# Second norm's rows on ScalarE, with reordered sums and products, in a two-layer attention and feed-forward kernel

### What does this kernel compute?

```python
# attention over the heads of each row, 16 x 16 scores a row
Q = (x @ Wq.T).reshape(b, length, N_HEADS, D_K).swapaxes(-2, -1)
K = (context @ Wk.T).reshape(b, length, N_HEADS, D_K).swapaxes(-2, -1)
V = (context @ Wv.T).reshape(b, length, N_HEADS, D_K).swapaxes(-2, -1)
attn = softmax(einsum('blih,bljh->blij', Q, K) / sqrt(D_K))
valued = einsum('blij,bljh->blih', attn, V)
...
x = x + tanh(g_xattn[0]) * L0_xattn(layernorm(x), ctx_1024, Wq, Wk, Wv, Wo)
# shared expert plus one of 8 experts, picked by argmax(xf @ Wg), for xf = layernorm(x)
x = x + tanh(g_ffn[0]) * L0_ffn(layernorm(x), w1s, w2s, w3s, W1, W2, W3, Wg)
...
```

### What was edited?

ScalarE computes the second norm's rows as `x * rstd + (-mean * rstd)`, in three activations (negated mean, its product with the root, the rows), each of which counts `xn2_ready` up, so that its waits go by threes; VectorE's `normal_rows` goes. The mean's activation stands ahead of the softmax's Exp, the other two behind it. A small Exp of a constant stands between, ahead of the wait for VectorE's shift. On TensorE `out_rows` moves behind the second half of the up products, and `queries` behind the second norm's transposes. On VectorE `add_attended` moves ahead of the second `mult`, `guarded_first` ahead of the moments and `guarded` behind the exponentials' sums; the sums of the values' products stand alone (`value_sums`), ahead of the reciprocal, and `add_shared` ahead of `attended`.

```diff
--- before.py
+++ after.py
@@ -472,7 +472,7 @@
 
             def keep_rows(n):
 
-                sp.wait_ge(s["xn2_ready"], n + 1)
+                sp.wait_ge(s["xn2_ready"], 3 * n + 3)
                 sp.dma_start(xs[n * P:(n + 1) * P, :], XH[:, n % 2, :]).then_inc(xh_out[n % 2], 16)
 
             for t in range(3, T):
@@ -629,7 +629,7 @@
                             first_root(t0)
                         if hf == 0 and isinstance(n, int) and n == T - 1:
                             second_root(T - 2)
-                            gp.wait_ge(s["xn2_ready"], T - 1)
+                            gp.wait_ge(s["xn2_ready"], 3 * (T - 1))
 
             sweep_a(gp, step)
             second_root(T - 1)
@@ -806,7 +806,7 @@
 
             def normal_rows(t3):
 
-                pe.wait_ge(s["xn2_ready"], num(t3) + 1)
+                pe.wait_ge(s["xn2_ready"], 3 * num(t3) + 3)
                 flip(PB[3], XH[:, t3[1], :], s["x2T_done"])
 
             def gate(t3):
@@ -818,9 +818,10 @@
                 t0, t3, t4 = of(0), of(3), of(4)
                 if t3 is not None:
                     attended(t3)
-                    out_rows(t3)
                 if t4 is not None:
                     up_half(t4, 1)
+                if t3 is not None:
+                    out_rows(t3)
                 if t0 is not None and first(t0, 1):
                     warm(PB[0], 8)
                     pe.wait_ge(exact, 6)
@@ -837,14 +838,14 @@
                         pe.wait_ge(s["kv_sb"], n)
                     product(PB[4][:, :], lambda k: CTX[:, t0[1], k, :], lambda k: WKV0[:, k, :], KD,
                             s["kv_done"])
-                    if not first(t0, 1):
-                        queries(t0)
                     if first(t0, 2) and not first(t0, 1):
                         pair_products()
                 if t4 is not None:
                     down_rows(t4)
                 if t3 is not None:
                     normal_rows(t3)
+                if t0 is not None and not first(t0, 1):
+                    queries(t0)
                 if t3 is not None:
                     gate(t3)
                     up_half(t3, 0)
@@ -1237,6 +1238,30 @@
                 act.activation(AT[:, :, :].rearrange("p k t -> p (k t)"), PB[3][:, 0:D], ACT.Copy)\
                     .then_inc(s["aT_sb"], 1)
 
+            def less_mean(t3):
+
+                n3 = num(t3)
+                act.wait_ge(s["ln2_agg"], n3 + 1)
+                if not first(t3, 1):
+                    act.wait_ge(s["xn2_ready"], 3 * n3)
+                act.activation(MV[:, 0, 0:1], MV[:, 1, 0:1], ACT.Identity, scale=-1.0).then_inc(s["xn2_ready"], 1)
+
+            def scaled_rows(t3):
+
+                n3 = num(t3)
+                act.wait_ge(s["ln2_rstd"], n3 + 1)
+                act.wait_ge(s["xn2_ready"], 3 * n3 + 1)
+                act.activation(MV[:, 0, 1:2], MV[:, 0, 0:1], ACT.Identity, scale=MV[:, 1, 3:4])\
+                    .then_inc(s["xn2_ready"], 1)
+                if not first(t3, 2):
+                    act.wait_ge(s["x2T_done"], n3 - 1)
+                    act.wait_ge(xh_out[t3[1]], 16 * t3[0])
+                act.wait_ge(s["xn2_ready"], 3 * n3 + 2)
+                if not isinstance(n3, int):
+                    act.sem_inc(held, 1)
+                act.activation(XH[:, t3[1], :], X[:, n3, :], ACT.Identity, scale=MV[:, 1, 3:4],
+                               bias=MV[:, 0, 1:2]).then_inc(s["xn2_ready"], 1)
+
             def normal_rows(t3):
                 act.wait_ge(s["x2T_done"], num(t3) + 1)
                 act.activation(X2T[:, t3[1], :, :].rearrange("p k t -> p (k t)"), PB[3][:, 0:D], ACT.Copy)\
@@ -1287,6 +1312,9 @@
                         act.activation(TG[:, :], GATE[:, :], ACT.Tanh).then_inc(tanh_s, 1)
                     elif first(t0, 2):
                         pair_products()
+                if t3 is not None:
+                    less_mean(t3)
+                    act.activation(MV[:, 0, 2:3], MHALF[:, :], ACT.Exp)
                 if t1 is not None:
                     n1 = num(t1)
                     act.wait_ge(s["shifted"], n1 + 1)
@@ -1297,8 +1325,8 @@
                     act.activation(PR[:, t1[1], :], SC[:, :], ACT.Exp, scale=ROW1[:, t1[1], 3:4])\
                         .then_inc(s["exp_done"], 1)
                 if t3 is not None:
+                    scaled_rows(t3)
                     normal_rows(t3)
-                if t3 is not None:
                     logits(t3)
                 if t0 is not None and first(t0, 2) and not first(t0, 1):
                     fold_up()
@@ -1325,11 +1353,15 @@
                 gelu(a, 0)
                 attended(b)
                 gelu(a, 1)
+                less_mean(b)
+                scaled_rows(b)
                 normal_rows(b)
                 logits(b)
                 gelu(b, 0)
                 attended(c)
                 gelu(b, 1)
+                less_mean(c)
+                scaled_rows(c)
                 normal_rows(c)
                 logits(c)
                 gelu(c, 0)
@@ -1602,6 +1634,8 @@
 
             def moments(t, r, nm):
 
+                if not first(t, 1):
+                    dve.wait_ge(s["xn2_ready"], 3 * num(t))
                 hold(s[nm + "_stats"], num(t) + 1)
                 dve.bn_aggr(MV[:, r, 0:2], ST[:, r, :]).then_inc(s[nm + "_agg"], 1)
 
@@ -1642,37 +1676,30 @@
                 dve.tensor_reduce(SM[:, 1, :], PR[:, t2[1], :].rearrange("p (i j) -> p i j", i=DK),
                                   AX.X, ALU.add).then_inc(s["sums"], 1)
 
-            def normal_rows(t3):
-
-                n3 = num(t3)
-                dve.wait_ge(s["ln2_rstd"], n3 + 1)
-                if not first(t3, 2):
-                    dve.wait_ge(s["x2T_done"], n3 - 1)
-                    dve.wait_ge(xh_out[t3[1]], 16 * t3[0])
-                dve.tensor_scalar(XH[:, t3[1], :], X[:, n3, :], MV[:, 1, 0:1], MV[:, 1, 3:4],
-                                  ALU.subtract, ALU.mult).then_inc(s["xn2_ready"], 1)
-
             def shares(t2):
 
                 dve.wait_ge(s["sums"], num(t2) + 1)
                 dve.reciprocal(RI[:, :], SM[:, 1, :]).then_inc(s["recip"], 1)
 
+            AOV = AOP.rearrange("p (i h) -> p i h", i=DK)
+
+            def value_sums(t2, hf):
+
+                H2 = NH // 2
+                dve.wait_ge(s["av_half"], 2 * num(t2) + hf + 1)
+                dve.tensor_reduce(
+                    AOV[:, :, hf * H2:(hf + 1) * H2],
+                    PRODV[:, :].rearrange("p (f i h j) -> p f i h j", f=2, i=DK, h=H2)
+                    [:, hf, :, :, 0:DK // 2], AX.X, ALU.add).then_inc(s["av_read"], 1)
+
             def attended(t2):
 
                 n2 = num(t2)
-                aov = AOP.rearrange("p (i h) -> p i h", i=DK)
-                H2 = NH // 2
-                for hf in range(2):
-                    dve.wait_ge(s["av_half"], 2 * n2 + hf + 1)
-                    dve.tensor_reduce(
-                        aov[:, :, hf * H2:(hf + 1) * H2],
-                        PRODV[:, :].rearrange("p (f i h j) -> p f i h j", f=2, i=DK, h=H2)
-                        [:, hf, :, :, 0:DK // 2], AX.X, ALU.add).then_inc(s["av_read"], 1)
                 dve.wait_ge(s["av_read"], 2 * n2 + 2)
                 dve.wait_ge(s["recip"], n2 + 1)
                 if not first(t2, 1):
                     dve.wait_ge(s["aT_done"], n2)
-                dve.tensor_tensor(AO[:, :].rearrange("p (i h) -> p i h", i=DK), aov,
+                dve.tensor_tensor(AO[:, :].rearrange("p (i h) -> p i h", i=DK), AOV,
                                   spread(RI[:, :].rearrange("p (i o) -> p i o", o=1), 2, NH),
                                   ALU.mult).then_inc(s["a_ready"], 1)
 
@@ -1691,32 +1718,34 @@
                     mult(t4, 0)
                 if t1 is not None:
                     score_sums(t1)
+                if t3 is not None:
+                    add_attended(t3)
                 if t4 is not None:
                     mult(t4, 1)
-                if t3 is not None:
-                    add_attended(t3)
                 if t3 is not None:
                     hold(s["x1_ready"], num(t3) + 1)
                     stats(t3, 1, "ln2")
                 if t1 is not None:
                     row_max(t1)
+                if t0 is not None:
+                    guarded_first(t0)
                 if t3 is not None:
                     moments(t3, 1, "ln2")
                 if t1 is not None:
                     shift(t1)
+                if t2 is not None:
+                    exp_sums(t2)
                 if t3 is not None:
                     guarded(t3, 1, "ln2")
-                if t0 is not None:
-                    guarded_first(t0)
                 if t2 is not None:
-                    exp_sums(t2)
+                    value_sums(t2, 0)
+                if t2 is not None:
+                    value_sums(t2, 1)
                     shares(t2)
-                if t3 is not None:
-                    normal_rows(t3)
```

(8 more changed lines are left out.)

### What does the profiler show before the change?

How to read it: one execution, slowest core, us unless ns; L and a number is a source line. 1 busy time by engine, 2 the same in 40 slices (tenths; PEclk the granted TensorE clock), 3 DMA queues, 4 the chain that set the end, 5 groups by cost and what they waited for, 6 DMA issues and landing times.

```text
span 764.2 us, 12814 instructions
## 1 busy us (share of the span) xinstructions
PE 693.4 (91%) x4381; PEld 592.6 (78%) x4381; DVE 633.0 (83%) x927; ACT 392.4 (51%) x699; POOL 422.0 (55%) x304
## 2 busy tenths in 40 slices
PE   6739999999999889889999999999977899999996
PEld 4428878787878778657788888888866899989996
DVE  3788999999999964789999999999877867677653
ACT  2313443344443321247777777777634575555643
POOL 3788888888888881414998666666021311110000
PEclk9968999999999999989999999999999999999999
DMA  9501010101127012140544426000010101000000
GB/s 277 211 16 40 29 29 27 27 27 37 46 51 336 8 62 70 35 166 20 195 169 188 187 72 243 27 28 22 15 35 15 49 21 56 29 28 8 16 15 21
DMA packets 28642, 56.43 MB, mean 74 GB/s; under 512 B 3408, under 2 KB 24656, under 8 KB 27440
## 3 DMA queue, kind: packets, MB, share of 16 engines
q1 hardware_dynamic: 23408, 47.64, 17.5%
q0 software_dynamic: 1872, 5.11, 2.4%
q10 hardware_dynamic: 3312, 3.02, 1.2%
HBM read 48.55 MB, written 7.21 MB: 73 GB/s over the span
## 4 chain that ended last, share of the span: by engine, by line
PE 49%; DVE 19%; POOL 12%; issue 10%; ACT 7%; DMA 2%; DVEq 0%; SPq 0%; POOLq 0%; ACTq 0%
PE bank L750 19%; PE bank L741 16%; PE bank L1002 9%; POOL PRODV L624 8%; PE bank L758 4%; DVE PRODQ L1577 2%; POOL PRODV L626 2%; DVE SLOT_r L1965 2%; DVE bank L1586 2%; DVE PRODV_r L1965 2%; DVE bank L1667 2%; DVE STC L2053 1%; ACT L1477 1%; ACT XS L1477 1%; ACT L1297 1%
## 5 line engine op out<-in xcount | busy, mean ns | idle before, releaser
L624 POOL TENSOR_TENSOR PRODV<-SHARED 128x2048 f32<-128x2048 f32 x32 | 144.6, 4519 | 30.4 <-DVE bank L1667 25.0
L741 PE MATMUL bank<-ROWS,SLOT 128*128 128x128 f32 x1024 | 123.1, 280 | 0.0
L741 PEld LDWEIGHTS bank<-ROWS,SLOT 128*128 128x128 f32 x1024 | 120.7, 195 | 0.8
L717 POOL TENSOR_TENSOR RS<-VE,MHALF 128x2 f32<-128x2 f32 x16 | 13.1, 818 | 151.2 <-DVE VE L2060 151.2
L626 POOL TENSOR_TENSOR PRODV<-PRODV 128x1024 f32<-128x1024 f32 x32 | 74.8, 2337 | 2.5
L1586 DVE TENSOR_REDUCE bank<-PRODQ 128x256 f32<-128x4096 f32 x16 | 70.7, 4419 | 0.1
L1577 DVE TENSOR_TENSOR PRODQ<-bank,SHARED 128x4096 f32<-128x4096 f32 x16 | 70.6, 4413 | 0.0
L1965 DVE TENSOR_TENSOR PRODQ_r<-SLOT,ROWS_r 128x1024 fp32r<-128x1024 f32 x44 | 63.5, 1473 | 0.7 <-ACT ROWS_r L1384 0.6
L641 POOL DMA_INDIRECT XS<-normal_rows,INV x23 | 26.8, 1164 | 64.6 <-PE bank L758 42.9
L741 PE MATMUL bank<-SLOT,HA 128*128 128x256 f32 x256 | 58.3, 381 | 2.4 <-DVE HA L1775 2.4
L1965 DVE TENSOR_TENSOR W_r<-SLOT,PRODQ_r 128x1024 fp32r<-128x1024 f32 x44 | 58.6, 1332 | 1.7 <-ACT PRODQ_r L1351 1.7
(11 more groups left out here) (275 smaller groups left out, 1914.0 us busy)
## 6 DMA issues: line engine op xcount, KB each, us to landing
SLOT<-wexp SPq DMA_DIRECT2D x9, 3072.0 KB, 11.5
ROWS<-xT SPq DMA_DIRECT2D x16, 128.0 KB, 2.3
SHARED<-ctxT SPq DMA_DIRECT2D x16, 128.0 KB, 2.4
X<-x SPq DMA_DIRECT2D x16, 128.0 KB, 2.4
normal_rows<-ROWS SPq DMA_DIRECT2D x16, 128.0 KB, 1.7
WET<-ctxT SPq DMA_DIRECT2D x4, 512.0 KB, 8.4
out<-X SPq DMA_DIRECT2D x16, 128.0 KB, 1.7
expert_rows<-YS ACTq DMA_DIRECT2D x12, 128.0 KB, 1.7
```

The costliest lines, as they stand in the source:

```text
L624: gp.tensor_tensor(o, pr, v, ALU.mult).then_inc(s["av_prod"], 1)
L741: last = pe.matmul(dst, lhs(k), rhs(k), start=(k == 0), stop=(k == chunks - 1))
```

### How fast was the old version?

| | |
|---|---|
| time, median of 3 runs | 765.23 us (764.88 to 766.99) |
| the profiled execution | 766.02 us, span 764.2 us |
| granted TensorE clock, mean | 0.98 |
| TensorE busy | 693.4 us (91%) |
| VectorE busy | 633.0 us (83%) |
| ScalarE busy | 392.4 us (51%) |
| GpSimd busy | 422.0 us (55%) |

### What did the forecast say?

VectorE and TensorE, both nearly full, were taken to bound the first part: step 15.85 us, 0.85 us less, times about 12 gives 10 us, less some 0.5 us in the drain: 756.0 us, range 751.5 to 762.0.

### What happened to the run time?

Run time went down by 1.6%.

The change makes the kernel 1.6% faster: 753.43 us, median of 4 runs (752.42 to 754.61), against 765.33 us (764.88 to 766.99), ratio 0.984 (95% interval 0.982 to 0.986). The forecast was 756.0 us in a range of 751.5 to 762.0. The profiled execution took 752.42 us, with a span of 750.6 us.

The account below looks back on a forecast made before the run.

Parts of the forecast that it names:

- That a gain needs both engines: First part: VectorE's step of 16.72 us and TensorE's of 16.41 us have almost no slack to each other; both must shrink.
- VectorE's step, 16.72 us less 0.41 us of rows and 0.71 us of wait, 15.60 us: First part: VectorE loses the second norm's rows operation and its wait for GpSimd's root, 1.12 us of a step.
- the sum for TensorE: First part: the new order covers both waits for ScalarE's copies of turned rows, 16.41 - 0.94 = 15.47 us a step.
- the forecast of 15.85 us: First part: the step taken for the kernel after the change, 0.85 us less than before.
- 0.2 to 0.3 us of new wait ahead of the second transposes: TensorE, first part: ScalarE's chain up to the second norm's rows ends about when the down products end, adding this wait.
- the loop that the prediction named: First part: queries, scores, sums, norm, table load, row scaling, transposes, queries; at 16.9 us, kernel 768 us; slower given 0.07.
- A gain of 0.85 us in each of twelve steps: First part: about 12 steps have all five tiles in work, so 12 x 0.85 = 10 us gained.
- 0.5 us back in the drain: End of the first part: the two scalings lengthen the way to the router, taking some 0.5 us off the gain.

### Why was the prediction right, and which of its readings were not?

**The main cause.** Before, the step of the first part (16.68 us, with five tiles in work at once) was set by a loop of GpSimd and VectorE, and the change breaks it. GpSimd computes the second norm's root behind its value products; VectorE's rows waited for the root; the sums of the value products stood behind the rows; and GpSimd's next products waited for the first half of those sums. The timeline of the kernel before shows one turn (POOL is GpSimd, DVE VectorE; a line has start, duration, and in the bracket the idle time before it and what ended it):

```profile
106.98 4.53 POOL L624 TENSOR_TENSOR PRODV<-SHARED 128x2048 f32<-128x2048 f32 x1 [1.76 <-DVE bank L1667]
...
111.60 2.34 POOL L626 TENSOR_TENSOR PRODV<-PRODV 128x1024 f32<-128x1024 f32 x1
...
113.89 0.55 POOL L564 TENSOR_TENSOR ROW<-ROW,MHALF 128x1 f32<-128x1 f32 x1
...
114.41 4.53 POOL L624 TENSOR_TENSOR PRODV<-SHARED 128x2048 f32<-128x2048 f32 x1
...
119.02 2.34 POOL L626 TENSOR_TENSOR PRODV<-PRODV 128x1024 f32<-128x1024 f32 x1
...
121.31 0.55 POOL L557 TENSOR_TENSOR MV<-MV,MHALF 128x1 f32<-128x1 f32 x1
...
122.41 2.35 DVE L1667 TENSOR_REDUCE bank<-PRODV 128x128 f32<-128x1024 f32 x2
...
123.71 4.52 POOL L624 TENSOR_TENSOR PRODV<-SHARED 128x2048 f32<-128x2048 f32 x1 [1.85 <-DVE bank L1667]
```

From 106.98 to the root at 121.31 GpSimd works 14.33 us almost without a gap; root, VectorE's rows (0.41 us at 122.08) and the first half of the sums take 2.40 us more, to 123.71: 16.73 us, the step. Three kernels with the rows ahead of the sums, otherwise different, had this step: 16.68 us before, 16.67 us with TensorE's new order alone, 16.68 us with VectorE's and TensorE's new orders but the rows on VectorE ahead of the sums. When the rows were then moved between the two halves of the sums, still on VectorE, the step fell to 15.35 us and the kernel took 750.68 us (ratio 0.982; the change has 0.984, and the intervals overlap). So the loop was the limit, and what the change gained by moving the rows to ScalarE, a step of 15.76 us and 753.43 us, is that the sums no longer stand behind the root. The engine itself was not the point. VectorE's other moves (residual sums, epsilons, shared expert) were not put back by themselves, so that their share isn't known; with all of them in place and the rows ahead of the sums, the step was still 16.68 us.

**That a gain needs both engines: right.** The prediction put TensorE's step at 16.41 us, close behind VectorE's. In the trace before, TensorE's gates do follow each other by 16.40 to 16.41 us up to 206.84 us, with waits of 0.47 us alone, and by 16.60 to 16.71 us in the three steps behind: it ran late, at its own pace, until it had caught up with the slower loop. In the change with TensorE's old order put back, the step was 16.41 us and the time 764.63 us, no gain (ratio 0.9999). With TensorE's new order alone on the kernel before it was 16.67 us and 762.39 us. Only together they reach 15.76 us and 753.43 us, and neither of the two small effects (0.2 and 2.5 us) hints at the 11.9 us of both.

**VectorE's step, 16.72 us less 0.41 us of rows and 0.71 us of wait, 15.60 us: wrong as a limit.** The prediction took the wait for the root as a cost of VectorE that adds to its work. The wait was the slack that the loop over GpSimd left on VectorE. With the rows put back on VectorE ahead of the sums, VectorE was ready sooner, the wait grew from 0.71 to 1.50 us and the step stayed at 16.68 us; with the rows between the sums the step was 15.35 us, less than these 15.60 us, though VectorE still had the rows. GpSimd's own wait of 1.85 us for the sums was in view in the trace before and was not used. What holds is the sum for TensorE, 16.41 us less the two waits of 0.47 us, 15.47 us: with the 0.31 us that it waited for ScalarE's rows this makes 15.78 us, and the step is 15.76. That the forecast of 15.85 us came so near although it lies on VectorE's 15.60 us is in part luck: that sum happened to come out 0.13 us from TensorE's.

**0.2 to 0.3 us of new wait ahead of the second transposes, for ScalarE's chain of table load, exponentials and rows: right.** TensorE waited 0.30 to 0.31 us there. Two parts of the chain were not as described. The rows took 0.60 us, not the 0.41 us taken over from an Identity with constant factors, and the scaling of the mean, held to be tiny, 0.28 us. The Trainium skill, page "ScalarE: Activation LUTs", section "What ACT_TABLE_LOAD costs", gives 186 ns plus 0.833 ns a column with constant scale and bias and about 93 ns more for each operand that is a column of values; by that, estimated, 256 columns take 0.40 us with none and 0.59 us with two, and the traces agree (0.41 and 0.60 us).

And the loop that the prediction named, from the queries over scores, sums, norm, table load, rows and transposes back to the queries, is not the one that closes. The mean's activation starts 0.49 us behind the start of the key copy here (115.80 to 116.29), and 0.50 us behind it with TensorE's old order, where VectorE's moments had ended 0.68 us ahead of it; so it follows the copy. The loop runs from the second transposes through TensorE's work to the keys (103.67 to 115.80 us, 12.13 us) and from there through ScalarE's copy, table load, exponentials and rows back (3.63 us): 15.76 us. VectorE, idle 0.67 to 0.79 us a step for the queries, is not in it.

**A gain of 0.85 us in each of twelve steps: nearly right.** It was 15.76 us against a mean of 16.68 us, so 0.92 us a step, not 0.85. Ten steps gave 9.2 us and the opening 2.8 us, together 12.0 where 10 were forecast; the drain gave back 1.1 us more than forecast. That makes up 0.9 of the 2.6 us by which the time came out below the forecast. The rest is not assigned: the traces differ by more than that behind the router, where the program is the same.

**0.5 us back in the drain: too small.** It was 1.56 us between the last score products and the router. With the rows on VectorE, ahead of the sums or between them, it was 0.35 us, so the rows on ScalarE cost 1.2 us. Counted from the last score products, and against the run with the rows between the sums, the gate comes later by 0.29 us for the first of the last three tiles and by 0.31 and 0.32 us more for the others; 0.28 us come between the last two, where GpSimd's last products wait for the rows. The first of these rows stands on ScalarE behind the table load and two exponentials, the others behind a Gelu and the two scalings.

**The queries behind the second transposes are worth little.** They cover the gate's 0.47 us wait, but stretch ScalarE's chain into a wait of 0.30 us; with the queries alone put back ahead of the down products the step was 15.97 us and the time 757.42 us. The small exponential, meant to load the table early, is worth nothing measurable: without it 15.78 us a step and 754.61 us, since the table load starts 0.70 us behind the key copy's start either way.

What stays open: which of two nearly full engines sets the 15.35 us step with the rows between the sums (VectorE was busy 152.5 and TensorE 153.0 of the 153.5 us of ten steps, which lie between 15.24 and 15.61 us), and why the opening differs by up to 4.8 us among the kernels. The granted clock over the first 88 us was 0.83 to 0.90, lowest in the kernel with the longest opening (the rows between the sums, with the 4.56 us operation shown below), but 0.86 in the one with the shortest as in four others. So the 2.8 us that the opening gave here are not shown to come from the change.

### What carries over to other kernels?

An idle time of a busy engine isn't a cost to subtract until it is known who is waiting in turn: follow the releaser on, and if two engines wait for each other once a step, add up the loop (here GpSimd's 14.33 us and the 2.40 us of root, rows and first sums) before adding up any engine's work. If the loop is the limit, look first for an order on the same engine that takes the waiting instruction out of it; here that was worth at least as much in a step (15.35 against 15.76 us) as moving the work to another engine. And where a second engine stands within 2% of the same limit, test each half of a change alone, and do not drop a half for showing nothing: alone the two gave 0.0% and 0.4%, together 1.6%.

### What did the runs show of the hardware?

With the rows on VectorE between the sums, one of the 16 rows operations took 4.56 us where the others take 0.41. It began just behind a GpSimd product and ended with it:

```profile
54.06 4.47 POOL L624 TENSOR_TENSOR PRODV<-SHARED 128x2048 f32<-128x2048 f32 x1
54.13 4.56 DVE L1654 TENSOR_SCALAR ROWS<-X,MV 128x256 f32<-128x256 f32 x1 [0.87 <-POOL MV L557]
```

That step took 19.95 us (score products at 41.23 and 61.18), against 16.32 us in the kernel after. In the 13 steps behind it the rows began 0.14 to 0.50 us ahead of GpSimd's product and took 0.40 to 0.42 us; where the product followed within 0.16 us (twice), it took 4.64 and 4.66 us, and else 4.52 to 4.56. Before, GpSimd always stood waiting while the rows ran (16 of them, 0.411 to 0.416 us), and on ScalarE all 16 took 0.60 us, whatever GpSimd did. The Trainium skill, page "GPSIMD Engine Reference", section "Specifications", says that GpSimd's interfaces to SBUF are shared with VectorE, with contention for VectorE instructions in a two-port mode or with two SBUF inputs; this one event agrees with it, but it happened once, and which of the two conditions holds was not tested. In the same run VectorE's score sums and products of 4.4 us ran beside GpSimd's products without such stretching.

With TensorE's new order alone on the kernel before, TensorE stood still for 2.01 us ahead of the first down products behind the last score products. The granted clock, 1.00 in the 11.5 us ahead of 266.5 us, was 0.69 in the 5.5 us behind, a mean of stretches at 2.4 and at 1.2 GHz, and the 16 products took 5.41 us instead of 3.72. That lengthened its drain by 1.7 us. The length of the stop alone does not tell when this happens: at the same place the kernel after stood still for 1.75 us, the kernel before for 2.37 and the one with the rows on VectorE ahead of the sums for 2.40 us, and all three kept a granted clock of 1.00. The lines with the new order alone and of the kernel before:

```profile
266.70 5.41 PE L741 MATMUL bank<-SLOT,HA 128*128 128x256 f32 x16 [2.01 <-DVE HA L1776]
...
268.83 1.35 PE L741 MATMUL bank<-SLOT,HA 128*128 128x256 f32 x5 [2.37 <-DVE HA L1775]
```
